# Mixture-of-experts kernel: an expert's first weight pair is loaded one step sooner, a staging tile gets two places, and ScalarE's and VectorE's work in an expert is reordered

## What was changed

The first pair of the next expert is now loaded inside the current expert, after the first piece of W2 has been split and before the last piece of W2 is loaded; before, it was loaded after that last piece, once the second piece had been split. GpSimd's accumulating DMAs for that pair are issued at the end of an expert in both versions. The first half of `upper`, which takes N1, has two places used by turns, so that `n1_take` of pair i waits for the fold of pair i-2 instead of i-1 (and `n2_take`, whose place stays single, now waits for the fold of pair i-1 itself). The warm-up operand moves into `scratch` to make room. ScalarE's and VectorE's programs for an expert keep their operations and run them in another order.

```diff
-SPLIT_ORDER = [("G1", 0), ("G2", 0), ("G3", 0), ("G1", 1), ("G4", 0), ("G2", 1), ("G3", 1), ("G4", 1),
-               ("G1", 2), ("G2", 2), ("G3", 2), ("G1", 3), ("G2", 3), ("G4", 2), ("G3", 3), ("W3",), ("G4", 3),
+SPLIT_ORDER = [("G1", 0), ("G3", 0), ("G2", 0), ("G4", 0), ("G1", 1), ("G3", 1), ("G2", 1), ("G4", 1),
+               ("G1", 2), ("G2", 2), ("G3", 2), ("G4", 2), ("G1", 3), ("G3", 3), ("G2", 3), ("G4", 3), ("W3",),
                ("W2", 0), ("W2", 1), ("W2", 2), ("W2", 3)]
...
-        upper = scratch[:, 0:4 * HALF].rearrange("p (c h b) -> p c h b", c=2, h=2)
-        lower = scratch[:, 4 * HALF:6 * HALF].rearrange("p (h b) -> p h b", h=2)
-        at_quarter = 6 * HALF
+        upper = scratch[:, 0:6 * HALF].rearrange("p (c h b) -> p c h b", c=3, h=2)
+        lower = scratch[:, 6 * HALF:8 * HALF].rearrange("p (h b) -> p h b", h=2)
+        at_quarter = 8 * HALF
...
-            with sp.Fori(1, E) as e:
-
-                sp.wait_ge(slot_ready, splits(e) - 2)
-                load_blocks(e, 0)
-                load_a22(e, 0)
+
+            sp.wait_ge(slot_ready, splits(1) - 2)
+            load_blocks(1, 0)
+            load_a22(1, 0)
+            for e in range(1, E):
+
                 sp.wait_ge(slot_ready, splits(e))
                 load_blocks(e, 1)
                 load_a22(e, 1)
...
                 sp.wait_ge(slot_ready, split(e, "G4", 3))
                 load_w2(e, 2)
+                if e < E - 1:
+
+                    sp.wait_ge(slot_ready, split(e, "W2", 0))
+                    load_blocks(e + 1, 0)
+                    load_a22(e + 1, 0)
                 sp.wait_ge(slot_ready, split(e, "W2", 1))
                 load_w2(e, 3)
...
             def n1_take(e, i):
                 act.wait_ge(slot_used, used(e, ("P1", i)))
-                if i > 0:
-
-                    act.wait_ge(upper_done, PAIRS * (e - 1) + i)
-                act.activation(upper[:, 0, :, :], halved(banks[N_BANK[i]]), ACT.Copy).then_inc(n1_taken, 1)
+                if i > 1:
+
+                    act.wait_ge(upper_done, PAIRS * (e - 1) + i - 1)
+                act.activation(upper[:, 2 * (i % 2), :, :], halved(banks[N_BANK[i]]), ACT.Copy).then_inc(n1_taken, 1)
 
             def n2_take(e, i):
                 act.wait_ge(slot_used, used(e, ("P6", i)))
+                if i > 0:
+
+                    act.wait_ge(upper_done, PAIRS * (e - 1) + i)
...
             with act.Fori(1, E) as e:
                 g1_hi(e, 0)
-                g2_hi(e, 0)
                 g3_hi(e, 0)
                 take_hidden2(e, 0)
                 take_hidden2(e, 1)
                 take_hidden2(e, 2)
+                g2_hi(e, 0)
+                n1_take(e, 0)
+                g4_hi(e, 0)
                 g1_hi(e, 1)
-                g4_hi(e, 0)
-                n1_take(e, 0)
+                p5_take(e, 0)
+                g3_hi(e, 1)
+                n2_take(e, 0)
                 take_hidden2(e, 3)
-                p5_take(e, 0)
                 g2_hi(e, 1)
-                n2_take(e, 0)
-                g3_hi(e, 1)
...
-                g4_hi(e, 2)
                 pair_h1(e, 1)
-                g3_hi(e, 3)
+                g4_hi(e, 3)
+                n1_take(e, 3)
                 w3_split(e)
-                n1_take(e, 3)
-                g4_hi(e, 3)
+                w2_hi(e, 0)
                 p5_take(e, 3)
                 n2_take(e, 3)
                 c21_take(e, 2)
+                w2_hi(e, 1)
                 pair_h1(e, 2)
-                w2_hi(e, 0)
-                w2_hi(e, 1)
+                w2_hi(e, 2)
                 c21_take(e, 3)
-                w2_hi(e, 2)
                 pair_h1(e, 3)
                 w2_hi(e, 3)
...
             with dve.Fori(1, E) as e:
+                g1_lo(e, 0)
                 sum2(e, 0)
                 sum4(e, 0)
-                g1_lo(e, 0)
-                g2_lo(e, 0)
                 g3_lo(e, 0)
...
+                w3_lo(e)
+                w2_lo(e, 0)
+                c21_fold(e, 2)
                 c11_sum(e, 3)
-                w3_lo(e)
-                c21_fold(e, 2)
-                g4_lo(e, 3)
                 c12_sum(e, 3)
                 pair_h1_lo(e, 2)
                 upper_fold(e, 3)
+                w2_lo(e, 1)
+                gate_output(e, 0)
                 c22_sum(e, 3)
-                gate_output(e, 0)
                 gate_output(e, 1)
+                gate_output(e, 2)
+                gate_output(e, 3)
                 lower_fold(e, 3)
-                w2_lo(e, 0)
-                gate_output(e, 2)
-                w2_lo(e, 1)
                 c21_fold(e, 3)
                 w2_lo(e, 2)
-                gate_output(e, 3)
                 pair_h1_lo(e, 3)
                 w2_lo(e, 3)
...
+            sum_blocks(1, 0)
             for e in range(1, E):
-                for i in range(PAIRS):
...
+                for i in range(1, PAIRS):
+                    sum_blocks(e, i)
                 for o in range(OUT3):
                     for t in range(T):
                         n = o * T + t
...
                 pool.dma_start(gates[:], gates_dram[one(e)].rearrange("e t b -> (e t) b").partition_broadcast(P)) \
                     .then_inc(gates_landed, DMA)
+                if e < E - 1:
+                    sum_blocks(e + 1, 0)
```

More of the change, by code:

```diff
@@ L157, in moe_towers @@
         w_raw = sb("w_raw", [UNITS * UNIT])
-        scratch = sb("scratch", [2 * KX * BATCH + BATCH])
+        scratch = sb("scratch", [2 * KX * BATCH + 2 * BATCH])
         prm = sb("prm", [NSMALL])
@@ L163, in moe_towers @@
         red = sb("red", [3, BT * T])
-        warm = sb("warm", [BATCH], BF16)
         ones = sb("ones", [1])
@@ L190, in moe_towers @@
         turned = scratch[:, 2 * KX * BATCH:2 * KX * BATCH + BATCH]
+        warm = scratch[:, 2 * KX * BATCH + BATCH:2 * KX * BATCH + BATCH + BATCH // 2].bitcast(BF16)
         tail_out = sums
@@ L571, in _ @@
             for _ in range(WARM):
-                pe.matmul(banks[BANK_HIDDEN1[MG - 1]][:], warm[:, 0:P], warm[:], start=True, stop=True)
+                pe.matmul(banks[BANK_HIDDEN1[MG - 1]][:], warm[:, 0:P], warm, start=True, stop=True)
             first_tile()
@@ L717, in n1_take, with n2_take @@
                 act.wait_ge(slot_used, used(e, ("P1", i)))
+                if i > 1:
+                    act.wait_ge(upper_done, PAIRS * (e - 1) + i - 1)
+                act.activation(upper[:, 2 * (i % 2), :, :], halved(banks[N_BANK[i]]), ACT.Copy).then_inc(n1_taken, 1)
+            def n2_take(e, i):
+                act.wait_ge(slot_used, used(e, ("P6", i)))
                 if i > 0:
                     act.wait_ge(upper_done, PAIRS * (e - 1) + i)
-                act.activation(upper[:, 0, :, :], halved(banks[N_BANK[i]]), ACT.Copy).then_inc(n1_taken, 1)
-            def n2_take(e, i):
-                act.wait_ge(slot_used, used(e, ("P6", i)))
                 act.activation(upper[:, 1, :, :], halved(banks[N_BANK[i]]), ACT.Copy).then_inc(n2_taken, 1)
@@ L803, in _ @@
                 take_hidden2(e, 2)
+                g2_hi(e, 0)
+                n1_take(e, 0)
+                g4_hi(e, 0)
                 g1_hi(e, 1)
-                g4_hi(e, 0)
-                n1_take(e, 0)
+                p5_take(e, 0)
+                g3_hi(e, 1)
+                n2_take(e, 0)
                 take_hidden2(e, 3)
-                p5_take(e, 0)
                 g2_hi(e, 1)
-                n2_take(e, 0)
-                g3_hi(e, 1)
                 n1_take(e, 1)
                 g4_hi(e, 1)
+                p5_take(e, 1)
                 g1_hi(e, 2)
-                p5_take(e, 1)
-                g2_hi(e, 2)
                 n2_take(e, 1)
                 c21_take(e, 0)
+                g2_hi(e, 2)
                 pair_h1(e, 0)
@@ L821, in _ @@
                 n1_take(e, 2)
+                g4_hi(e, 2)
+                p5_take(e, 2)
                 g1_hi(e, 3)
-                p5_take(e, 2)
                 n2_take(e, 2)
+                g3_hi(e, 3)
+                c21_take(e, 1)
                 g2_hi(e, 3)
-                c21_take(e, 1)
-                g4_hi(e, 2)
                 pair_h1(e, 1)
-                g3_hi(e, 3)
+                g4_hi(e, 3)
+                n1_take(e, 3)
                 w3_split(e)
-                n1_take(e, 3)
-                g4_hi(e, 3)
+                w2_hi(e, 0)
                 p5_take(e, 3)
@@ L956, in c11_sum @@
                 dve.wait_ge(slot_used, used(e, ("P2", i)))
-                dve.tensor_tensor(upper[:, 0, :, :], halved(banks[P2_BANK[i]]), upper[:, 0, :, :],
-                                  ALU.add).then_inc(upper_summed, 1)
+                n1 = upper[:, 2 * (i % 2), :, :]
+                dve.tensor_tensor(n1, halved(banks[P2_BANK[i]]), n1, ALU.add).then_inc(upper_summed, 1)
             def c12_sum(e, i):
@@ L977, in upper_fold @@
                 dve.wait_ge(upper_summed, 2 * PAIRS * (e - 1) + 2 * i + 2)
```

(57 more changed lines are left out.)

## The program it belongs to

```python
# x (512, 1024); E = 8 experts, T = 2 tasks, all float32
h = relu(einsum('bi,eio->beo', x, eW1) + eb1)          # 1024 -> 1024 for each expert
h = relu(einsum('beh,eho->beo', h, eW2) + eb2)          # 1024 -> 512
expert_out = einsum('beh,eho->beo', h, eW3) + eb3       # 512 -> 256
gates = softmax(einsum('bi,tie->bte', x, gW) + gb, axis=-1)
tin = einsum('bte,bed->btd', gates, expert_out)
th = relu(einsum('btd,tdh->bth', tin, tW1) + tb1)       # a small tower for each task
th = relu(einsum('bth,tho->bto', th, tW2) + tb2)
return sigmoid(einsum('bth,tho->bto', th, tW3) + tb3)[..., 0]
```

## Baseline

| what | value |
|---|---|
| median of 3 runs | 594.58 us (593.83 to 595.05) |
| the profiled execution's own time | 594.49 us |
| its span | 592.7 us |
| TensorE busy | 573.4 us (97%) |
| VectorE busy | 442.2 us (75%) |
| ScalarE busy | 303.8 us (51%) |
| GpSimd busy | 107.1 us (18%) |
| HBM read | 85.10 MB, mean 144 GB/s |

### Its profile

The page is one execution under the profiler, slowest core; times in us unless marked ns, Lnnn a source line. Parts: engine busy times, 40 slices in busy tenths (PEclk is TensorE's granted clock), DMA queues, the critical chain, the costliest instruction groups (busy, mean ns, idle before and its releaser), DMA issues.

```text
span 592.7 us, 8710 instructions
## 1 busy us (share of the span) xinstructions
PE 573.4 (97%) x2867; PEld 479.3 (81%) x2867; DVE 442.2 (75%) x555; ACT 303.8 (51%) x413; POOL 107.1 (18%) x102
## 2 busy tenths in 40 slices
PE   9999999999999999999999999999899999999998
PEld 6788888877887878878888778878788787887776
DVE  7955388865999298883888659993888839888493
ACT  3545376426664086623764256631856327653553
POOL 0001310141203411052101512024110431104000
PEclk9999999999999999999999999999999999999999
DMA  8432863357712966339633676238663396435100
GB/s 315 158 106 90 197 198 88 107 204 185 172 42 105 279 143 164 92 119 229 194 90 106 189 191 166 56 106 264 145 157 105 106 249 166 117 106 183 67 1 0
DMA packets 39406, 85.30 MB, mean 144 GB/s; under 512 B 3409, under 2 KB 8657, under 8 KB 39394
## 3 DMA queue, kind: packets, MB, share of 16 engines
q1 hardware_dynamic: 29970, 65.98, 33.0%
q0 software_dynamic: 9280, 18.91, 17.6%
q10 hardware_dynamic: 144, 0.26, 0.1%
HBM read 85.10 MB, written 0.04 MB: 144 GB/s over the span
## 4 chain that ended last, share of the span: by engine, by line
PE 67%; DMA 15%; issue 7%; DVE 5%; ACT 4%; SPq 1%; ACTq 0%; DVEq 0%
PE psum L450 27%; DMA w_raw<-eW_pairs 15%; PE psum L453 14%; PE psum L320 8%; PE psum L322 8%; PE psum L321 8%; DVE w_lo L900 3%; ACT w_hi L692 3%; DVE h_lo L911 1%; PE psum L572 1%; PE psum L434 1%; ACT scratch L721 1%; SPq L338 0%; PE psum L550 0%; ACT scratch L770 0%
## 5 line engine op out<-in xcount | busy, mean ns | idle before, releaser
L900 DVE TENSOR_TENSOR w_lo<-w_raw,w_hi 128x1024 fp32r<-128x1024 f32 (+2 forms) x107 | 145.3, 1360 | 12.4 <-ACT w_hi L759 5.0
L320 PE MATMUL psum<-h_hi,w_hi 128*128 128x512 f32 (+1 forms) x340 | 132.2, 389 | 7.8 <-DVE w_lo L900 7.0
L321 PE MATMUL psum<-h_lo,w_hi 128*128 128x512 f32 (+1 forms) x340 | 131.6, 387 | 0.0
L322 PE MATMUL psum<-h_hi,w_lo 128*128 128x512 f32 (+1 forms) x340 | 131.6, 387 | 0.0
L450 PE MATMUL psum<-t_both,w_hi 128*128 128x512 f32 x448 | 122.6, 395 | 7.4 <-ACT scratch L721 7.4
L450 PEld LDWEIGHTS psum<-t_both,w_hi 128*128 128x128 f32 x448 | 77.0, 189 | 19.1 <-issue 8.5
L450 PE MATMUL psum<-x_both,w_hi 128*128 128x512 f32 x336 | 92.1, 395 | 0.0
L1279 POOL TENSOR_TENSOR scratch<-scratch 128x512 f32<-128x512 f32 x28 | 49.9, 1791 | 208.9 <-DVE scratch L1016 208.9
L692 ACT ACTIVATE w_hi<-w_raw 128x1536 fp32r<-128x1536 f32 x28 | 41.5, 1482 | 80.6 <-DMA w_raw<-eW_pairs 80.6
L320 PEld LDWEIGHTS psum<-h_hi,w_hi 128*128 128x128 f32 x340 | 63.9, 188 | 22.2 <-issue 8.3
L453 PEld LDWEIGHTS psum<-t_both,w_lo 128*128 128x128 f32 x448 | 68.7, 189 | 9.5
(11 more groups left out here) (95 smaller groups left out, 654.4 us busy)
## 6 DMA issues: line engine op xcount, KB each, us to landing
w_raw<-eW_pairs SPq DMA_DIRECT2D x28, 768.0 KB, 4.3
w_raw<-eW SPq DMA_DIRECT2D x40, 512.0 KB, 3.4
scratch<-eW_pairs SPq DMA_DIRECT2D x28, 256.0 KB, 4.7
w_raw<-eW_pairs SPq DMA_DIRECT2D x28, 256.0 KB, 4.7
w_raw<-eW_pairs POOLq DMA_DIRECT2D x28, 256.0 KB, 5.3
scratch<-eW_pairs POOLq DMA_DIRECT2D x28, 256.0 KB, 6.0
scratch<-gates_dram POOLq DMA_DIRECT2D x8, 512.0 KB, 5.4
w_raw<-eW_first SPq DMA_DIRECT2D x7, 512.0 KB, 6.2
```

The costliest lines, as they stand in the source:

```text
L320: pe.matmul(bank, weights_hi, moving_hi, start=first, stop=False)
L321: pe.matmul(bank, weights_hi, moving_lo, start=False, stop=False)
L322: return pe.matmul(bank, weights_lo, moving_hi, start=False, stop=last)
L900: dve.tensor_tensor(wide(w_lo, slots), raw, wide(w_hi, slots).bitcast(F32), ALU.subtract).then_inc(slot_ready, 1)
```

## On the chip

Run time went down by 2.4%.

| what | before | after |
|---|---|---|
| median | 594.21 us (592.56 to 595.05) | 579.64 us (578.81 to 580.14) |
| ratio, 95% interval | | 0.9757 [0.9732, 0.9781] |
| span of the profiled execution | 592.7 us | 577.0 us |
| TensorE busy | 573.4 us (97%) | 569.5 us (99%) |
| GpSimd busy | 107.1 us | 94.7 us |

The kernel is 14.6 us (2.4%) faster; the kernel before ran once more beside the changed one, so its median here is of four runs. The lines of code have moved: the products' matmuls (L450, L453) are L456 and L459, the split into `w_lo` (L900) is L909, N1's take (L721) is L727, and the first cast of a pair (L692) is L698.

A forecast was written before the change was run, and what follows sets the result against it. TensorE, busy 97% of the span, was taken to bound the kernel; 14.4 us of stops plus 2 us of slow restarts, less 2 us of new stops, made 14 us off: 580.5 us, between 577 and 587 us.

The forecast's parts named there:

- the split's late position: Second layer's start: VectorE splits W2's first piece only at 256.54 us, for 2.31 us; moving it sooner ends the 7.0 us stop.
- an earlier cast and an earlier load of the piece: W2's first piece: cast many operations sooner, its load no longer waiting for a late split of pair 2; no separate size.
- the pair's late landing: First pair: ScalarE's queue began only at 276.59 us, after 11.24 us of waiting for blocks, delaying N1's take; 7.4 us stop.
- the earlier load: First pair: blocks loaded sooner let GpSimd's sums land some microseconds earlier, so the 7.4 us stop should go.
- N1's take ahead of the next pair's work: ScalarE's queue at the first pair: this order should help end P6's stop; no separate size.
- 14.4 us of stops: TensorE's two recurring stops, 7.4 us in six and 7.0 us in seven, both expected to go.
- 2 us of slow restarts: TensorE after the stops: slow matmuls, 1.19 us for four, add perhaps 2 us to the gain.
- 2 us for new small stops: Charge against the gain for the thin margins that the new order leaves.
- thin margins: New order: 2 us charged; strongest counter-case, 2.5 us or more of waiting in every expert, about 597 us; slower had chance 0.07.
- the last lower sum behind a gate operation: New order: this sum now stands behind a gate operation, a thin margin; part of the 2 us charge.
- N2's take behind a cast of pair 1: New order: N2's take now follows that cast, a thin margin; part of the 2 us charge.
- four gate operations waiting for GpSimd: New order: four gate operations in a row wait for GpSimd's adds, a thin margin; part of the 2 us charge.

## Looking back

### Why the prediction was right, and where it named the wrong part

**The main cause.** TensorE bounds the kernel, and the change took away the two stops that came back in the loop over experts: one where the second layer waited for the low part of W2's first piece (7.0 us in seven), and one where P6 of the first pair waited for ScalarE's take of N1, the result of P1 (7.4 us in six). The changed kernel has neither, and an expert takes 66.5 us of TensorE time without a gap, 69.5 us before. One stretch of VectorE's queue, the last dozen operations of an expert, is enough to remove both. With nothing changed but that stretch (the splits of W2's first two pieces ahead of the four gate operations, and those four together) the kernel took 576.73 us against 595.14 us, ratio 0.9688 [0.9645, 0.9732], and no stop of either kind was left in the loop.

**The stop at the second layer.** The prediction said that this is the split's late position in VectorE's queue. That was right. Moving that single operation ahead of the gate operations gave 584.39 us against 593.38 us and left none of the recurring stops there. The prediction also counted on an earlier cast and an earlier load of the piece; neither was needed, as both stood where they were in that run. The split had been slow as well: 2.31 us where it began while GpSimd's add ran, while the next split of the same shape took 1.21 us.

**The stop at N1's take.** The prediction gave it to the pair's late landing, and named the earlier load as what cures it, with N1's take ahead of the next pair's work as a help. The cause holds: with only the early load the stop left all six experts that had it (one of 1.5 us was new, at expert 1), and the kernel took 585.88 us against 593.38 us, with ScalarE's order untouched. So the take's new place was not needed. But in the changed kernel the early load was not needed either. With the new orders and the load back at its late place the kernel took 577.52 us, no slower than the changed kernel's 579.64 us (the ratios' intervals, [0.9684, 0.9773] and [0.9732, 0.9781], overlap).

The step that the prediction left out is what the late load waits for: the split of W2's second piece, in the same stretch of VectorE's queue. The pair's blocks are complete only after an accumulating DMA of GpSimd, and that DMA needs both the plain load and a free GpSimd queue. Before, the load came last in all six passes: it was issued 2.7 us after the second layer's start, GpSimd's queue was free at 7.3 us, and the DMA went out at 9.4 to 9.8 us. The new orders put that split sooner, so that even the late load is issued 2.3 us before the second layer's start, and they put the four gate operations together, so that GpSimd's queue is free at 3.1 us. The DMA then goes out at 3.2 to 4.7 us with the late load and at 3.1 us with the early one, and TensorE waits for neither.

How much of this each of the two does was not tested by itself, but the traces speak for the earlier split: with only the early load, and with that and the one split moved, the gate operations stay apart, GpSimd's queue is free at 7.0 to 7.3 us as before, the DMA goes out then, and no pass stops. In the kernel with only W2's first split moved, the one pass of six whose DMA went out at 7.2 us had no stop, and the five at 8.6 to 9.9 us had one each. By these rows an accumulating DMA at about 7.3 us is soon enough, and the gate operations would not have had to stand together. That is an estimate; no run has the earlier second split alone.

**N1's second place.** The prediction gave it no share, and alone it changed nothing: 594.08 us against 595.14 us, ratio 0.9986 [0.9959, 1.0012]. The stop was at pair 0, whose take never waited for a fold.

**The size.** The sum was 14.4 us of stops, plus 2 us of slow restarts, less 2 us for new small stops, so 14 us off; measured were 14.6 us of median and 15.7 us of span. That it came so close is in part luck: two terms were too small and cancelled. The stops had cost more than their waits and 2 us: without the 3.4 us that came back at expert 1 the span would have fallen by 19.1 us (15.7 and 3.4), of which 14.4 us are the waits that vanished, so about 4.7 us were slow matmuls and hand-overs around a stop. This is an estimate from one execution of each kernel. One stop shows it: before, the wait of 0.88 us at 286.18 us set the products behind it back by 1.38 us (4.66 us from 284.66 to 289.32 us, against 3.28 us from 281.10 to 284.38 us after). And 3.4 us were given back, not 2.

**Where it was given back.** The prediction feared thin margins in every expert: the last lower sum behind a gate operation, N2's take behind a cast of pair 1, four gate operations waiting for GpSimd. None of these made TensorE wait in the loop. The loss was all in the first pair of expert 1, which no step of the prediction looked at. Ahead of it stands expert 0, whose first layer is built another way, and nothing makes its pair land sooner; from P1 of pair 0 to P1 of pair 1 passed 11.78 us after (74.49 to 86.27 us) and 8.39 us before. The new orders cost part of it even with the late load: 10.26 us (74.58 to 84.84 us). VectorE's sums stand behind the long split there, and ScalarE's next cast waited for them, 3.25 us in that kernel and 3.24 us in the changed one. With only the end of VectorE's order changed the stretch took 8.39 us again.

The other part goes with what the early load brought along. In its kernels GpSimd waited longer for the store of the gates in front of the pair's accumulating DMA. The row of GpSimd after that wait, first in the changed kernel, then in the one with the new orders and the late load:

```profile
63.34 0.58 POOL L1273 DMA_DIRECT2D scratch<-gates_dram  x1 [3.97 <-DMA gates_dram<-scratch]
```

```profile
61.86 0.58 POOL L1268 DMA_DIRECT2D scratch<-gates_dram  x1 [2.40 <-DMA gates_dram<-scratch]
```

In the three kernels with the early load this wait was 3.97, 4.09 and 4.10 us, in the five without it 2.35 to 2.56 us; the two kernels with the early load and ScalarE's old order had a stop of 1.5 and 1.4 us at N1's take of expert 1, which the kernel before has not. SyncE's next load followed the store's issue by 0.72 us in the three, and by 0.86 or 0.87 us in the five. That the load gets ahead of part of the store is the likely reason; it was not tested. The load for expert 1 has the same place in all eight kernels. What differs is that in the three SyncE's loop is written out (`for` in place of `sp.Fori`), and there its three issues follow each other by 0.37 and 0.48 us, against 0.42 and 0.57 or 0.58 us in the others. So the early load gave nothing here beside the new orders, and the written-out loop that came with it likely cost about 1.5 us (11.78 us less 10.26 us at expert 1).

### What to carry to other kernels

When a busy engine stops at the same place in each pass, follow the chain through every queue that the late data passes, and ask which comes last, in several passes and not in one. Here the accumulating DMA waited for the plain load, and the load for a split in VectorE's queue. The load could go ahead of the split, or the split ahead of other work; either took the stop away, and the second of them gained nothing more. Put work that the bounding engine wants next ahead of work that it does not wait for. A new order is to be checked on the first pass of a loop by itself, as what precedes it is not what precedes the others.

### What the runs showed of the hardware

Where VectorE's and GpSimd's work on two operands from SBUF met, the one that began second took longer. Rows of both engines in the kernel before, in order of time:

```profile
255.04 2.72 POOL L1279 TENSOR_TENSOR scratch<-scratch 128x512 f32<-128x512 f32 x2 [26.33 <-DVE scratch L1016]
256.54 2.31 DVE L900 TENSOR_TENSOR w_lo<-w_raw,w_hi 128x1024 fp32r<-128x1024 f32 x1
259.43 1.21 DVE L900 TENSOR_TENSOR w_lo<-w_raw,w_hi 128x1024 fp32r<-128x1024 f32 x1
259.59 2.21 POOL L1279 TENSOR_TENSOR scratch<-scratch 128x512 f32<-128x512 f32 x1 [1.82 <-DVE scratch L1016]
260.89 1.98 DVE L900 TENSOR_TENSOR w_lo<-w_raw,w_hi 128x1024 fp32r<-128x1024 f32 x1
```

The splits that began inside an add took 2.31 and 1.98 us. The one at 259.43 us, ahead of the add, took 1.21 us, as long as the same split at 178.22 us with no add near it, and it was the add behind it that took 2.21 us. On average over its 28 adds GpSimd needed 1791 ns before and 1338 ns after, where the adds run beside VectorE's gate operations, which read one operand from PSUM and took 742 and 748 ns:

```profile
L1279 POOL TENSOR_TENSOR scratch<-scratch 128x512 f32<-128x512 f32 x28 | 49.9, 1791 | 208.9 <-DVE scratch L1016 208.9
L1016 DVE SCALAR_TENSOR_TENSOR scratch<-psum,prm,scratch 128x512 f32<-128x512 f32 x28 | 20.2, 742 | 5.0 <-issue 5.0
```

```profile
L1294 POOL TENSOR_TENSOR scratch<-scratch 128x512 f32<-128x512 f32 x28 | 37.0, 1338 | 197.3 <-DVE scratch L1026 197.0
L1026 DVE SCALAR_TENSOR_TENSOR scratch<-psum,prm,scratch 128x512 f32<-128x512 f32 x28 | 20.9, 748 | 5.3 <-PE psum L322 4.2 <-POOL scratch L1294 1.1
```

The Trainium skill, page "SBUF — State Buffer", section "Who interferes with whom", says that a VectorE instruction with two SBUF inputs contends with a GpSimd instruction that reads SBUF, and one with at most one SBUF input (outside the two-port modes) does not. Both halves agree with these rows. So with the four gate operations together GpSimd's last add ends sooner (2.6 us after the second layer's start, and 6.7 us before) for two reasons: less of VectorE's work stands between the gate operations that feed it, and its adds run beside work that leaves it alone.
